# Attention heads on TensorE in another order: maxima turned first, one burst of eight V tiles, row sums, then scores

## The chip, the cores and the metric

The kernel runs on one core of a Trainium2 chip. The metric is the device time in microseconds (us) of one launch. Three runs of the kernel before gave 2721.84 to 2722.26 us, median 2722.21 us. The profiled execution took 2721.03 us.

## What is computed

The input x holds 8 sequences of 1024 tokens of width 512. A layer norm, an 8-head attention with heads of 64, an output projection with a second layer norm, and then a gated channel mix follow one another. The change touches the attention alone:

```python
qk = x @ W_qk + b_qk                       # 8 heads of 64, q and k
v = (x @ W_v + b_v).reshape(b, s, H, D_HEAD)
sim = jnp.einsum('bihd,bjhd->bhij', q, k) * scale
attn = jax.nn.softmax(sim, axis=-1)
o = jnp.einsum('bhij,bjhd->bihd', attn, v)
```

Arithmetic is float32 in effect: operands are split into a high part and a rest, so one projection step is three products.

## The kernel before, in words

The program is two passes: the attention writes its output, split into high part and rest, to scratch memory, and the mix pass reads it. Each engine has its own instruction stream, written out by hand, and waits on semaphores. There is no planner: the order is that of the code. 64 heads (8 sequences of 8) go one after the other.

For a head, TensorE does this, each a matmul of 512 columns except where said:

- `project_qk`: 12 matmuls for each half of q and k, into the one bank `ps_misc`. ScalarE writes the high parts (`store_qk_hi`, two instructions, L591 and L592), VectorE the rests (`store_qk_lo`, two instructions, L403 and L405), and SyncE copies halves between partitions by DMA.
- `rows`: 16 matmuls (L780), each half a key range for one tile of queries, whose maxima VectorE reduces (`reduce_max`, L417). They alternate between two banks, so matmul j waits until the reduce of matmul j-2 is done. After the sixteenth reduce `join_max` (L423) makes the negated maxima of the head.
- `turn_max` (L786): one small transpose of the maxima into a row. ScalarE copies it (L597) and SyncE places it by DMA as the 65th row of `qB` (`place_max_row`), which the scores need.
- `scores`: for each of 8 key tiles four matmuls (L800, L801), two banks in turn. ScalarE takes the exponential (L623), into one buffer of eight tiles. Scores of tile j wait for the exponential of tile j-2.
- `p_at_v`: a burst over four key tiles (L812), in which the two halves of the queries use the two halves of the array's columns; the trace shows 16 records for it, in 8 pairs that start together.
- `sum_rows` (L822): four records, after GpSimd has added the eight probability tiles (seven adds of L320 and L324).

Heads overlap: while head h does its scores, its successor h+1 gets `rows` and its second q/k half, and h+2 its first half. In the kernel before, the first burst of head h stands among its own scores, the second at the start of head h+1, ahead of the row sums and `turn_max`.

Four kinds of head differ in what else they carry. Places 1 to 5 are plain. Place 6 (turning) also transposes part of the next sequence's input. Place 7 (early V) transposes the rest and makes four V tiles of the next sequence, place 0 (late V) the other four. The last sequence has plain heads up to place 6 and then a final head.

Of the kernel before, what the change touches and what calls it, by code (L numbers as in the profile page):

```python
# [26 lines left out]
KC = C // P  # L27
# [26 lines left out]
def attention_pass(nc, x, w_qk, b_qk, w_v, b_v, w_out, w_r, spare, stage, o_hi_scratch, o_lo_scratch, inv_scratch, ln1_stats,  # L54
                   ident):
    with ExitStack() as ctx:
# [137 lines left out]
        with nc.Block() as block:  # L194

            @block.sync
            def _(sp):
# [51 lines left out]
                def head(b, h, last):  # L249
# [37 lines left out]
            def _(pool):  # L287
# [55 lines left out]
                pool.wait_ge(wv_hi_done, 1)  # L343
                pool.tensor_tensor(wv_lo[:, :, :], wv_raw, f32(wv_hi[:, :, :]), ALU.subtract).then_inc(wv_lo_done, 1)
# [22 lines left out]
            def _(dve):  # L367
# [95 lines left out]
                def plain_head(b, h, last):  # L463
# [99 lines left out]
            def _(act):  # L563
# [85 lines left out]

                def scaling_head(b, h):  # L650
                    store_qk_hi(b, h + 1, 0)
                    store_max_row(b, h)
                    store_sums(b, h - 1)
                    store_o(b, h - 1)
                    store_o_hi(b, h - 2)
                    store_qk_hi(b, h + 1, 1)
                    exponent(b, h, 0, 4)
# [10 lines left out]
                def turning_head(b, h):  # L668
                    store_qk_hi(b, h + 1, 0)
                    store_max_row(b, h)  # L670
                    store_sums(b, h - 1)
                    store_o(b, h - 1)
# [19 lines left out]
                def early_v_head(b, h):  # L692
                    store_qk_hi(b, h + 1, 0)
                    store_max_row(b, h)
# [3 lines left out]
                    store_o(b, h - 1)  # L698
# [27 lines left out]
            def _(pe):  # L726
# [116 lines left out]
                for i in range(3):  # L843
                    project_qk(0, 1, 0, 4 * i, 4 * i + 4)
                    rows(0, 0, 12 + i, 13 + i)
                rows(0, 0, 15, 16)

                def begin_head(b, h):

                    if h >= 1:  # L850
                        p_at_v(b, h - 1, 4)
                        sum_rows(b, h - 1, 8 * b + h + 1)
                    turn_max(b, h)

                def plain_head(b, h, last):
                    begin_head(b, h)
                    free_of_qk(b, h + 1, 0)
                    project_qk(b, h + 1, 1, 0, 4)
                    rows(b, h + 1, 0, 1)
                    project_qk(b, h + 1, 1, 4, 8)  # L860
# [13 lines left out]
                    scores(b, h, 4, 5)  # L874
                    rows(b, h + 1, 8, 10)
                    scores(b, h, 5, 6)
                    p_at_v(b, h, 0)
                    rows(b, h + 1, 10, 12)
                    scores(b, h, 6, 7)
                    rows(b, h + 1, 12, 13)  # L880
                    if more:
                        project_qk(b, h + 2, 0, 4, 8)
                    rows(b, h + 1, 13, 14)
                    scores(b, h, 7, 8)
                    rows(b, h + 1, 14, 15)
                    if more:
                        project_qk(b, h + 2, 0, 8, 12)
                    rows(b, h + 1, 15, 16)

                def late_v_head(b, h):  # L890
                    bb = b + h // HEADS
                    begin_head(b, h)
                    free_of_qk(b, h + 1, 0)
                    project_qk(b, h + 1, 1, 0, 4)
                    rows(b, h + 1, 0, 1)
                    project_qk(b, h + 1, 1, 4, 8)
                    rows(b, h + 1, 1, 2)
                    project_qk(b, h + 1, 1, 8, 12)
                    rows(b, h + 1, 2, 3)
                    if h == 0:  # L900
                        free_of_v(0, 3)
                    scores(b, h, 0, 1)
                    rows(b, h + 1, 3, 4)
                    scores(b, h, 1, 3)
                    rows(b, h + 1, 4, 6)
                    scores(b, h, 3, 4)
                    rows(b, h + 1, 6, 7)
# [8 lines left out]
                    p_at_v(b, h, 0)  # L916
# [8 lines left out]
                    rows(b, h + 1, 14, 15)  # L925
                    free_of_v(bb, 7)
                    project_qk(b, h + 2, 0, 0, 12)
                    rows(b, h + 1, 15, 16)

                def turning_head(b, h):  # L930
# [28 lines left out]
                    p_at_v(b, h, 0)  # L959
# [7 lines left out]
                    rows(b, h + 1, 12, 13)  # L967
                    project_qk(b, h + 2, 0, 4, 8)
                    rows(b, h + 1, 13, 14)
                    project_qk(b, h + 2, 0, 8, 12)  # L970
                    rows(b, h + 1, 14, 16)

                def early_v_head(b, h):
# [37 lines left out]
                    project_qk(b, h + 2, 0, 0, 12)  # L1011
                    rows(b, h + 1, 15, 16)

# [538 lines left out]
```

## Time and profile before

| | before |
|---|---|
| median of three runs | 2722.21 us |
| profiled execution, its own time | 2721.03 us |
| its span, first to last instruction | 2719.2 us |
| TensorE busy | 2625.8 us (97%) |
| VectorE, ScalarE, GpSimd busy | 1631.3, 1290.6, 1521.1 us |
| mean granted TensorE clock | 0.989 |

The span is the time from the first to the last instruction; 1.8 us of the profiled time lie around it. A matmul's end in the profile is modelled, so a busy TensorE is not one at its peak: how dense it works is read from the starts of its instructions in the timeline, which lists instructions in order of time.

### The profile page before, as it was taken

The page shows a single profiled execution, that of the slowest core. Times are in us where ns is not written, and L with a number is a line of the kernel's source. Part 1 is how long each engine was busy: PE and PEld are TensorE (multiplying, and loading weights), DVE is VectorE, ACT ScalarE, POOL GpSimd, SP SyncE. Part 2 cuts the span into 40 slices and gives each one's busy share as a digit, 9 for nine tenths or more (in the row PEclk, how much of TensorE's full clock was granted, in tenths as well). Part 3 has the DMA queues.
Part 4 walks back from the last instruction along what each step waited for, and adds up shares of the span by engine and source line. Part 5 has one row for each costly group of instructions (what it writes and reads, how often), then busy time and mean ns, then how long its engine had stood idle before and what let it go on. Part 6 is the DMA issues. An engine that isn't in the chain of part 4 may idle for free. (4 is left out here: it accounts for less than half of the span.)

```text
span 2719.2 us, 31997 instructions
## 1 busy us (share of the span) xinstructions
PE 2625.8 (97%) x11376; PEld 1782.0 (66%) x11376; DVE 1631.3 (60%) x2679; ACT 1290.6 (47%) x1833; POOL 1521.1 (56%) x819
## 2 busy tenths in 40 slices
PE   6999999999999999999999999999579999999999
PEld 5655656665565666556556666665358888888887
DVE  7555455456545545654554555455278787878785
ACT  3345346335534634553463455344245555555554
POOL 3576477567647756764775676577323333333333
PEclk9999999999999999999999999999779999999999
DMA  2222122122112212211221221122322222222220
GB/s 97 63 47 51 36 78 53 42 71 55 44 38 75 55 40 71 57 42 48 66 55 40 70 60 39 40 50 79 122 90 99 85 96 89 93 92 89 96 77 32
DMA packets 108410, 178.32 MB, mean 66 GB/s; under 512 B 22401, under 2 KB 22913, under 8 KB 108289
## 3 DMA queue, kind: packets, MB, share of 16 engines
q1 hardware_dynamic: 108288, 176.75, 22.5%
q8 instruction: 71, 1.16, 0.2%
q14 instruction: 51, 0.41, 0.0%
HBM read 92.02 MB, written 50.59 MB: 52 GB/s over the span
## 5 line engine op out<-in xcount | busy, mean ns | idle before, releaser
L417 DVE TENSOR_REDUCE half_max<-ps_max 128x1 f32<-128x512 f32 x1024 | 680.3, 687 | 549.7 <-PE ps_max L780 543.4
L324 POOL TENSOR_TENSOR acc<-acc,probs 128x1024 f32<-128x1024 f32 x384 | 914.0, 2380 | 157.5 <-ACT probs L623 109.2
L623 ACT ACTIVATE probs<-ps_st 128x1024 f32<-128x1024 f32 x512 | 522.0, 1023 | 591.8 <-PE ps_st L801 589.6
L812 PE MATMUL ps_o<-probs,v 128*64 128x512 f32 x2048 | 467.7, 598 | 0.0
L800 PE MATMUL ps_st<-qA,kA 128*128 128x512 f32 x1024 | 415.3, 406 | 13.9 <-DMA qB<-max_row 9.4
L801 PE MATMUL ps_st<-qB,kB 65*128 65x512 f32 x1024 | 408.2, 399 | 0.0
L780 PE MATMUL ps_max<-kA,qA 128*128 128x512 f32 x1024 | 386.8, 416 | 3.7 <-issue 1.4
L320 POOL TENSOR_TENSOR acc<-probs 128x1024 f32<-128x1024 f32 x64 | 152.8, 2387 | 287.6 <-ACT probs L623 287.6
L812 PEld LDWEIGHTS ps_o<-probs,v 128*64 128x64 f32 x2048 | 135.6, 136 | 265.4 <-issue 236.5
L780 PEld LDWEIGHTS ps_max<-kA,qA 128*128 128x128 f32 x1024 | 188.6, 188 | 138.6 <-issue 63.5
L800 PEld LDWEIGHTS ps_st<-qA,kA 128*128 128x128 f32 x1024 | 194.7, 190 | 82.3 <-ACT probs L623 32.7
L801 PEld LDWEIGHTS ps_st<-qB,kB 65*128 65x128 f32 x1024 | 194.7, 190 | 40.9
L739 PE MATMUL ps_misc<-xT_hi,wqk_lo 128*128 128x512 f32 x508 | 206.4, 406 | 12.8 <-DVE wqk_lo L450 9.3
L335 POOL TENSOR_TENSOR oT<-oT,spare 128x512 fp32r<-128x512 f32 x64 | 82.3, 1286 | 223.4 <-ACT spare L615 223.4
L739 PE MATMUL ps_misc<-xT_lo,wqk_hi 128*128 128x512 f32 x508 | 201.2, 396 | 0.0
L739 PE MATMUL ps_misc<-xT_hi,wqk_hi 128*128 128x512 f32 x508 | 201.0, 396 | 0.0
L591 ACT ACTIVATE kA<-ps_misc,bqk 64x512 fp32r<-64x512 f32 x127 | 86.6, 682 | 205.1 <-PE ps_misc L739 199.5
L410 DVE TENSOR_TENSOR v<-ps_misc,bv 128x512 f32<-128x512 f32 x60 | 41.5, 692 | 186.0 <-PE ps_misc L748 186.0
L403 DVE SCALAR_TENSOR_TENSOR kA<-ps_misc,bqk,kA 64x512 fp32r<-64x512 f32 x127 | 96.0, 756 | 66.3 <-ACT qA L592 66.0
L1453 PE MATMUL bank<-mix_wout_hi,o_lo 128*128 128x512 f32 x256 | 102.8, 402 | 22.5 <-DMA o_lo<-o_lo_scratch 19.1
L597 ACT ACTIVATE max_row<-ps_max 8x128 fp32r<-8x128 f32 x64 | 17.0, 266 | 225.7 <-PE ps_max L786 225.7
L1212 POOL TENSOR_TENSOR rstd_y<-mv_y,eps 128x4 f32<-128x4 f32 x16 | 3.2, 202 | 205.6 <-DVE mv_y L1257 205.6
(174 smaller groups left out, 4629.6 us busy)
## 6 DMA issues: line engine op xcount, KB each, us to landing
stage<-in_L_attn_x_dram SPq DMA_DIRECT2D x32, 512.0 KB, 5.8
qA<-qA SPq DMA_DIRECT2D x128, 128.0 KB, 2.3
kB<-kA SPq DMA_DIRECT2D x128, 128.0 KB, 2.4
o_hi_scratch<-spare SPq DMA_DIRECT2D x128, 128.0 KB, 2.3
o_lo_scratch<-oT SPq DMA_DIRECT2D x128, 128.0 KB, 2.4
o_hi<-o_hi_scratch SPq DMA_DIRECT2D x16, 1024.0 KB, 5.4
o_lo<-o_lo_scratch SPq DMA_DIRECT2D x16, 1024.0 KB, 7.7
xc<-in_L_attn_x_dram SPq DMA_DIRECT2D x16, 1024.0 KB, 5.2
```

The source lines that it names most:

```text
L320: pool.tensor_tensor(acc[:, :], probs[:, 0, :], probs[:, 1, :], ALU.add).then_inc(acc_done, 1)
L324: pool.tensor_tensor(acc[:, :], acc[:, :], probs[:, j, :], ALU.add).then_inc(acc_done, 1)
L403: dve.scalar_tensor_tensor(kA[i][0:DH, cols], ps[DH:P, :], bqk[DH:P, hd:hd + 1], f32(kA[i][DH:P, cols]), ALU.add, ALU.subtract).then_inc(k ...
L417: dve.tensor_reduce(half_max[:, r, kh:kh + 1], ps_max[(j + 1) % 2][:, :], AX_X, ALU.max).then_inc(max_done, 1)
L591: act.activation(kA[i][DH:P, cols], ps[DH:P, :], ACT.Identity, bias=bqk[DH:P, hd:hd + 1])
L623: act.activation(probs[:, j, :], ps_st[j % 2][:, :], ACT.Exp).then_inc(exp_done, 1)
L739: ins = pe.matmul(ps[:, :], w[:, kc, h % HEADS, :, :].rearrange("p s d -> p (s d)"), xt[:, kc, cols], start=(n == 0), stop=(n == 11))
L780: pe.matmul(ps_max[(j + 1) % 2][:, :], qA[h % 2][:, r * P:(r + 1) * P], kA[h % 2][:, kh * HALF:(kh + 1) * HALF], start=True, stop=True).th ...
L800: pe.matmul(ps_st[j % 2][:, cols], kA[h % 2][:, tile], qA[h % 2][:, cols], start=True, stop=False)
L801: ins = pe.matmul(ps_st[j % 2][:, cols], kB[h % 2][:, tile], qB[h % 2][:, cols], start=False, stop=True)
L812: ins = pe.matmul(ps_o[half * DH:(half + 1) * DH, :], v[:, j, hd * DH:(hd + 1) * DH], probs[:, j, half * HALF:(half + 1) * HALF], start=(j ...
L1453: ins = pe.matmul(out, a[:, kc, a_cols], b[:, kc, b_cols], start=(i == 0), stop=(i == len(prods) - 1))
```

## The change

The order of the attention's instructions changes on every engine; their number and shapes do not. On TensorE, `begin_head` now starts with `turn_max`, then does both bursts of the head before in one (all eight tiles; for place 0 only the last four, since place 7 still does its own first four inside), then the row sums. A common `front` puts the first scores directly behind the sums and spaces the next scores between projection steps and rows. The end of a plain head has two projection matmuls behind the last row. VectorE does `invert_sums` ahead of the second `store_qk_lo`. ScalarE copies the maxima first, then the q/k high part, the output and the sums, and in a plain head takes two exponentials ahead of the second q/k half. SyncE places the maxima ahead of the q/k copy. GpSimd gets one more wait at the start of the program: it makes the rest of W_v only after VectorE has made the rests of W_qk.

```diff
@@ SyncE, head
+                    place_max_row(b, h)
                     if has_next(b, h, 1, last):
                         copy_qk(b, h + 1, 0)
-                    place_max_row(b, h)
@@ GpSimd, once at the start
                 pool.wait_ge(wv_hi_done, 1)
+                pool.wait_ge(wq_lo_done, KC)
                 pool.tensor_tensor(wv_lo[:, :, :], wv_raw, f32(wv_hi[:, :, :]), ALU.subtract).then_inc(wv_lo_done, 1)
@@ VectorE, plain_head
                     reduce_max(b, h + 1, 0, 3)
-                    store_qk_lo(b, h + 1, 1)
-                    reduce_max(b, h + 1, 3, 4)
                     if h >= 1:
                         invert_sums(b, h - 1)
-                    reduce_max(b, h + 1, 4, 16)
+                    store_qk_lo(b, h + 1, 1)
+                    reduce_max(b, h + 1, 3, 16)
@@ ScalarE, plain_head (the other kinds alike in their first lines)
+                    store_max_row(b, h)
                     if more:
                         store_qk_hi(b, h + 1, 0)
-                    store_max_row(b, h)
                     if h >= 1:
+                        store_o(b, h - 1)
                         store_sums(b, h - 1)
-                        store_o(b, h - 1)
                     if h >= 2:
                         store_o_hi(b, h - 2)
+                    exponent(b, h, 0, 2)
                     if more:
                         store_qk_hi(b, h + 1, 1)
-                    exponent(b, h, 0, TT)
+                    exponent(b, h, 2, TT)
@@ TensorE
                 def begin_head(b, h):
 
+                    turn_max(b, h)
                     if h >= 1:
+                        if h % HEADS != 0:
+                            p_at_v(b, h - 1, 0)
                         p_at_v(b, h - 1, 4)
                         sum_rows(b, h - 1, 8 * b + h + 1)
-                    turn_max(b, h)
-
-                def plain_head(b, h, last):
+
+                def front(b, h):
                     begin_head(b, h)
+                    if h == 0:
+                        free_of_v(b, 3)
+                    scores(b, h, 0, 1)
                     free_of_qk(b, h + 1, 0)
                     project_qk(b, h + 1, 1, 0, 4)
                     rows(b, h + 1, 0, 1)
+                    scores(b, h, 1, 2)
                     project_qk(b, h + 1, 1, 4, 8)
                     rows(b, h + 1, 1, 2)
                     project_qk(b, h + 1, 1, 8, 12)
                     rows(b, h + 1, 2, 3)
-                    scores(b, h, 0, 1)
+                    scores(b, h, 2, 3)
                     rows(b, h + 1, 3, 4)
-                    scores(b, h, 1, 3)
-                    rows(b, h + 1, 4, 6)
                     scores(b, h, 3, 4)
-                    rows(b, h + 1, 6, 8)
+                    rows(b, h + 1, 4, 5)
+
+                def plain_head(b, h, last):
+                    front(b, h)
+                    scores(b, h, 4, 5)
+                    rows(b, h + 1, 5, 6)
...
                     scores(b, h, 7, 8)
-                    rows(b, h + 1, 14, 15)
+                    rows(b, h + 1, 13, 15)
                     if more:
-                        project_qk(b, h + 2, 0, 8, 12)
+                        project_qk(b, h + 2, 0, 8, 10)
                     rows(b, h + 1, 15, 16)
+                    if more:
+                        project_qk(b, h + 2, 0, 10, 12)
@@ TensorE, late_v_head (its front is now the common one)
+                    front(b, h)
+                    rows(b, h + 1, 5, 7)
...
-                    rows(b, h + 1, 14, 15)
+                    rows(b, h + 1, 14, 16)
                     free_of_v(bb, 7)
                     project_qk(b, h + 2, 0, 0, 12)
-                    rows(b, h + 1, 15, 16)
@@ TensorE, turning_head
                     rows(b, h + 1, 6, 7)
-                    p_at_v(b, h, 0)
                     rows(b, h + 1, 7, 9)
                     scores(b, h, 6, 7)
...
                     scores(b, h, 7, 8)
-                    rows(b, h + 1, 12, 13)
+                    rows(b, h + 1, 12, 14)
                     project_qk(b, h + 2, 0, 4, 8)
-                    rows(b, h + 1, 13, 14)
+                    rows(b, h + 1, 14, 16)
                     project_qk(b, h + 2, 0, 8, 12)
-                    rows(b, h + 1, 14, 16)
@@ TensorE, early_v_head
-                    project_qk(b, h + 2, 0, 0, 12)
+                    project_qk(b, h + 2, 0, 0, 4)
                     rows(b, h + 1, 15, 16)
+                    project_qk(b, h + 2, 0, 4, 12)
```

Two places show how instructions move. First TensorE at the seam between two plain heads, from the last row of maxima (`ps_max<-kA,qA`) to the transpose of the maxima (`ps_max<-ident,neg_max`). Before:

```order
L739 MATMUL ps_misc<-xT_hi,wqk_hi 128x512
L780 MATMUL ps_max<-kA,qA 128x512 [waits max_done]
L812 MATMUL ps_o<-probs,v 64x512 [waits exp_done]
...
L812 MATMUL ps_o<-probs,v 64x512
L822 MATMUL ps_max<-acc,ones 64x512 [waits acc_done,neg_max_done]
L822 MATMUL ps_max<-acc,ones 64x512
L786 MATMUL ps_max<-ident,neg_max 8x128 [waits neg_max_done]
L739 MATMUL ps_misc<-xT_hi,wqk_lo 128x512 [waits q_lo_done]
```

and after:

```order
L782 MATMUL ps_max<-kA,qA 128x512 [waits max_done] x2
L741 MATMUL ps_misc<-xT_hi,wqk_hi 128x512
L741 MATMUL ps_misc<-xT_hi,wqk_lo 128x512
L782 MATMUL ps_max<-kA,qA 128x512 [waits max_done]
L741 MATMUL ps_misc<-xT_lo,wqk_hi 128x512
L741 MATMUL ps_misc<-xT_hi,wqk_hi 128x512
L788 MATMUL ps_max<-ident,neg_max 8x128 [waits neg_max_done]
L814 MATMUL ps_o<-probs,v 64x512 [waits exp_done,o_copied]
```

Before, a burst of four V tiles stands between the last row and the first instruction that waits for the joined maxima; now two projection matmuls stand there.

Second, VectorE in a plain head, from the rest of q/k's first half through the sixteen reduces to the join. Before:

```order
L403 SCALAR_TENSOR_TENSOR kA<-ps_misc,bqk,kA 64x512 [waits qk_hi_done]
L405 SCALAR_TENSOR_TENSOR qB<-ps_misc,bqk,qA 64x512
L417 TENSOR_REDUCE half_max<-ps_max 128x1 [waits rows_done]
L427 RECIPROCAL inv_sq<-sums_sq 32x32 [waits sums_in]
L417 TENSOR_REDUCE half_max<-ps_max 128x1 [waits rows_done] x12
L423 TENSOR_REDUCE neg_max<-half_max 128x8 [waits max_done]
```

and after:

```order
L428 RECIPROCAL inv_sq<-sums_sq 32x32 [waits sums_in]
L404 SCALAR_TENSOR_TENSOR kA<-ps_misc,bqk,kA 64x512 [waits qk_hi_done]
L406 SCALAR_TENSOR_TENSOR qB<-ps_misc,bqk,qA 64x512
L418 TENSOR_REDUCE half_max<-ps_max 128x1 [waits rows_done] x13
L424 TENSOR_REDUCE neg_max<-half_max 128x8 [waits max_done]
```

The reciprocal has moved ahead of the two q/k rests; thirteen reduces follow them as before.

## Rows read from the trace of the kernel before

**Rows 1.** The page: span, and each engine's busy time

```profile
span 2719.2 us, 31997 instructions
PE 2625.8 (97%) x11376; PEld 1782.0 (66%) x11376; DVE 1631.3 (60%) x2679; ACT 1290.6 (47%) x1833; POOL 1521.1 (56%) x819
```

**Rows 2.** TensorE's waits, longest first: us in total, times, longest

```profile
PE ps_st L800 <- DMA qB<-max_row: 9.4, 8, 2.4
PE ps_misc L739 <- DVE wqk_lo L450: 9.3, 1, 9.3
PE ps_max L822 <- POOL acc L324: 6.3, 2, 4.2
```

**Rows 3.** Timeline of TensorE, one plain head: start, duration in us, instruction, count

```profile
408.66 0.27 PE L786 MATMUL ps_max<-ident,neg_max 128*8 128x128 f32 x1
...
414.35 0.40 PE L801 MATMUL ps_st<-qB,kB 65*128 65x512 f32 x1
414.80 0.50 PE L800 MATMUL ps_st<-qA,kA 128*128 128x512 f32 x1
...
417.62 0.51 PE L780 MATMUL ps_max<-kA,qA 128*128 128x512 f32 x1
417.96 0.39 PE L739 MATMUL ps_misc<-xT_hi,wqk_lo 128*128 128x512 f32 x1
418.19 0.39 PE L739 MATMUL ps_misc<-xT_lo,wqk_hi 128*128 128x512 f32 x1
...
420.99 0.40 PE L801 MATMUL ps_st<-qB,kB 65*128 65x512 f32 x1
...
425.47 0.40 PE L800 MATMUL ps_st<-qA,kA 128*128 128x512 f32 x1
...
429.90 0.39 PE L780 MATMUL ps_max<-kA,qA 128*128 128x512 f32 x1
430.22 3.65 PE L812 MATMUL ps_o<-probs,v 128*64 128x512 f32 x16
433.70 1.03 PE L822 MATMUL ps_max<-acc,ones 128*64 128x512 f32 x4
434.66 0.27 PE L786 MATMUL ps_max<-ident,neg_max 128*8 128x128 f32 x1
```

**Rows 4.** Timeline of VectorE in the same head, its idle time in brackets

```profile
413.87 0.76 DVE L403 SCALAR_TENSOR_TENSOR kA<-ps_misc,bqk,kA 64x512 fp32r<-64x512 f32 x1 [0.49 <-ACT qA L592]
...
415.33 0.67 DVE L417 TENSOR_REDUCE half_max<-ps_max 128x1 f32<-128x512 f32 x1
...
416.27 1.29 DVE L417 TENSOR_REDUCE half_max<-ps_max 128x1 f32<-128x512 f32 x2
...
430.33 0.69 DVE L417 TENSOR_REDUCE half_max<-ps_max 128x1 f32<-128x512 f32 x1 [0.47 <-PE ps_max L780]
431.05 0.17 DVE L423 TENSOR_REDUCE neg_max<-half_max 128x8 f32<-128x16 f32 x1
```

**Rows 5.** Timeline of ScalarE in the same head

```profile
412.46 0.68 ACT L591 ACTIVATE kA<-ps_misc,bqk 64x512 fp32r<-64x512 f32 x1 [1.75 <-PE ps_misc L739]
```

**Rows 6.** Timeline of GpSimd in the same head

```profile
418.49 14.98 POOL L324 TENSOR_TENSOR acc<-acc,probs 128x1024 f32<-128x1024 f32 x6
```

**Rows 7.** Timeline of TensorE and VectorE in a turning head

```profile
474.47 0.40 PE L780 MATMUL ps_max<-kA,qA 128*128 128x512 f32 x1
...
474.74 1.28 DVE L417 TENSOR_REDUCE half_max<-ps_max 128x1 f32<-128x512 f32 x2
```

**Rows 8.** VectorE's W_qk rests (min/median/max ns), and GpSimd's W_v rest

```profile
L450 DVE SCALAR_TENSOR_TENSOR wqk_lo<-probs,wqk_hi x4: 678/1232/4976, 20.4 to 23.3; 128x512 fp32r<-128x512 f32 x4
...
22.69 5.00 POOL L344 TENSOR_TENSOR wv_lo<-probs,wv_hi 128x2048 fp32r<-128x2048 f32 x1 [0.51 <-ACT wv_hi L630]
```

**Rows 9.** Last two heads: TensorE's transpose, GpSimd's first add of the last

```profile
1881.01 0.27 PE L786 MATMUL ps_max<-ident,neg_max 128*8 128x128 f32 x1
...
1914.53 2.39 POOL L320 TENSOR_TENSOR acc<-probs 128x1024 f32<-128x1024 f32 x1 [4.22 <-ACT probs L623]
```

More of the change, by code:

```diff
@@ L637, in plain_head @@
                 def plain_head(b, h, more):
+                    store_max_row(b, h)
                     if more:
                         store_qk_hi(b, h + 1, 0)
-                    store_max_row(b, h)
                     if h >= 1:
+                        store_o(b, h - 1)
                         store_sums(b, h - 1)
-                        store_o(b, h - 1)
                     if h >= 2:
                         store_o_hi(b, h - 2)
+                    exponent(b, h, 0, 2)
                     if more:
                         store_qk_hi(b, h + 1, 1)
-                    exponent(b, h, 0, TT)
+                    exponent(b, h, 2, TT)
                 def scaling_head(b, h):
+                    store_max_row(b, h)
                     store_qk_hi(b, h + 1, 0)
-                    store_max_row(b, h)
+                    store_o(b, h - 1)
                     store_sums(b, h - 1)
-                    store_o(b, h - 1)
                     store_o_hi(b, h - 2)
+                    exponent(b, h, 0, 2)
                     store_qk_hi(b, h + 1, 1)
-                    exponent(b, h, 0, 4)
+                    exponent(b, h, 2, 4)
                     keep_stats(b + 1)
@@ L668, in turning_head @@
                 def turning_head(b, h):
+                    store_max_row(b, h)
                     store_qk_hi(b, h + 1, 0)
-                    store_max_row(b, h)
+                    store_o(b, h - 1)
                     store_sums(b, h - 1)
-                    store_o(b, h - 1)
                     store_o_hi(b, h - 2)
@@ L692, in early_v_head @@
                 def early_v_head(b, h):
+                    store_max_row(b, h)
                     store_qk_hi(b, h + 1, 0)
-                    store_max_row(b, h)
+                    store_o(b, h - 1)
                     store_sums(b, h - 1)
@@ L842, in _ @@
                 free_of_qk(0, 0, 0)
-                for i in range(3):
-                    project_qk(0, 1, 0, 4 * i, 4 * i + 4)
-                    rows(0, 0, 12 + i, 13 + i)
+                rows(0, 0, 12, 13)
+                project_qk(0, 1, 0, 0, 4)
+                rows(0, 0, 13, 15)
+                project_qk(0, 1, 0, 4, 8)
                 rows(0, 0, 15, 16)
+                project_qk(0, 1, 0, 8, 12)
                 def begin_head(b, h):
+                    turn_max(b, h)
                     if h >= 1:
+                        if h % HEADS != 0:
+                            p_at_v(b, h - 1, 0)
                         p_at_v(b, h - 1, 4)
                         sum_rows(b, h - 1, 8 * b + h + 1)
-                    turn_max(b, h)
-                def plain_head(b, h, last):
+                def front(b, h):
                     begin_head(b, h)
+                    if h == 0:
+                        free_of_v(b, 3)
+                    scores(b, h, 0, 1)
                     free_of_qk(b, h + 1, 0)
@@ L873, in plain_head @@
                         project_qk(b, h + 2, 0, 0, 4)
-                    scores(b, h, 4, 5)
+                    rows(b, h + 1, 6, 8)
+                    scores(b, h, 5, 6)
                     rows(b, h + 1, 8, 10)
-                    scores(b, h, 5, 6)
-                    p_at_v(b, h, 0)
-                    rows(b, h + 1, 10, 12)
-                    scores(b, h, 6, 7)
-                    rows(b, h + 1, 12, 13)
                     if more:
                         project_qk(b, h + 2, 0, 4, 8)
-                    rows(b, h + 1, 13, 14)
+                    rows(b, h + 1, 10, 11)
+                    scores(b, h, 6, 7)
+                    rows(b, h + 1, 11, 13)
                     scores(b, h, 7, 8)
-                    rows(b, h + 1, 14, 15)
+                    rows(b, h + 1, 13, 15)
                     if more:
-                        project_qk(b, h + 2, 0, 8, 12)
+                        project_qk(b, h + 2, 0, 8, 10)
                     rows(b, h + 1, 15, 16)
+                    if more:
+                        project_qk(b, h + 2, 0, 10, 12)
                 def late_v_head(b, h):
                     bb = b + h // HEADS
[L892 to L907, printed above, removed]
+                    front(b, h)
+                    rows(b, h + 1, 5, 7)
                     free_of_qk(b, h + 1, 1)
@@ L966, in turning_head @@
                     scores(b, h, 7, 8)
-                    rows(b, h + 1, 12, 13)
+                    rows(b, h + 1, 12, 14)
                     project_qk(b, h + 2, 0, 4, 8)
-                    rows(b, h + 1, 13, 14)
+                    rows(b, h + 1, 14, 16)
                     project_qk(b, h + 2, 0, 8, 12)
-                    rows(b, h + 1, 14, 16)
                 def early_v_head(b, h):
```

3 lines of the change are left out of this document (removed).

## The prediction, as put on record before the run

> **What bounds the kernel now.** I read the page first, then TensorE's waits, then the timelines of one plain head, engine by engine. The page shows TensorE busy for 97% of the span and no other engine above 60% [rows 1]. The waits that the profile names come to little: 9.4 us for the DMA of the maxima, in eight places, 9.3 us once at the start, 6.3 us for GpSimd's sums at the end [rows 2]. So the bound is TensorE's stream, and the question is how dense it is. In a plain head the transposes of the maxima stand at 408.66 and 434.66: 26.0 us [rows 3]. From 418.19 to 420.99 stand twelve steps, 0.233 us each, and a V burst takes 3.48 us from its first pair to the sums, 0.43 us a pair [rows 3]. A plain head has 72 matmuls of 512 columns (24 projection, 16 rows, 32 scores), 16.8 us, and 18 pairs (16 V, 2 sums), 7.7 us: 24.5 us. So only 1.5 us of 26.0 are gaps. Nothing in the change takes work away; it can only trade these gaps for others.
>
> **The gaps that go, in a plain head.** From the last score before a burst (420.99) to the first after it (425.47) pass 4.48 us [rows 3]. Three ordinary steps and eight pairs are 4.14, so going into and out of a burst costs 0.34 us, and one of two such switches goes. Scores of tile 2 now start 0.45 us behind their forerunner instead of 0.23 (414.35 to 414.80) [rows 3], a wait for the first exponential, and a released matmul delays its follower by 0.1 more (417.62 to 417.96 is 0.34) [rows 3]: 0.3 us, gone, as the new order spaces scores 0, 1 and 2. The wait of the first row for the copied sums goes too, since scores and four projection steps (1.9 us) now precede it. Left of the 1.5 us is one switch with the transpose, which I take at 0.4.
>
> The Trainium skill, "TensorE: Matmul & The Clock Gate", section "Architectural detail: the array is 16× 32×32, not 1× 128×128", says that TensorE can pull weight loads ahead of running matmuls. By that alone a burst's edge would be free and joining two bursts would save nothing, which over the program makes the change some 20 us dearer than the sum below; the measured 0.34 us speaks against it here.
>
> **The gaps that come, in a plain head.** VectorE's chain decides. A row's reduce starts 0.43 us after the row (429.90 to 430.33), the join 0.72 after that and lasts 0.17 [rows 3, 4]. So the transpose may start some 1.38 us after the last row (0.06 for the signal). Before, a burst of 3.5 us lay between. Now the row itself and two projection steps do, 0.70 us: TensorE waits 0.7 us in every plain head, and V behind it.
>
> The rows stall too. Count from the first scores behind the sums. The second q/k half ends at 5.4, ScalarE needs 1.37 for its two instructions (0.68 each [rows 5]), so VectorE's first rest starts at 6.8, ends at 7.6, and the second holds it until 8.27 (413.87 to 415.33 is 1.46 [rows 4]). Row 4 is due at 7.5 and waits for that first rest: 0.1 and 0.1 refill. Row 5 is due at 8.9 and needs reduce 3, which runs 8.27 to 8.95: another 0.2. After that two rows stand between scores, twice followed directly by two more. A pair of reduces takes 1.29 us [rows 4], so from a pair's first row to the next pair's second must pass 0.43 + 1.29 + 0.06 = 1.78 us, and the seven steps in between give 1.63. Rows 9 and 14 wait 0.15 each, with refill 0.25. Sum of the row stalls 0.9 us. Row 15 then starts at 17.1, its reduce at 17.5, and the transpose runs at 18.5, 1.65 us of stalls in all. The head: 24.5 + 0.4 + 1.65 = 26.5 us, 0.5 us more. The bounds: without any row stall 0.4 us less than before, with every switch at its old price and 0.3 us of restart at V's first pair 0.8 more. I take 0.5, since each row stall follows from durations of one trace; 40 plain heads (five in each sequence): +20 us.
>
> **Other heads.** Turning, seven: begin_head aside, its order is the old one until the sixth scores. Row 6 started at 474.47 and reduces 5 and 6 ran from 474.74 for 1.28 us together [rows 7]; behind it stood a burst. Now rows 7 and 8 stand there and wait for those reduces, until 475.5 and 476.1, and the next scores start at 476.4 instead of 475.2: 1.2 us. Rows 14 and 15 stand together ahead of four projection steps, so the join ends 0.43 + 1.29 + 0.17 + some 0.1 = 2.0 us after row 14 and 1.4 are covered; with row 15's own stall that adds 0.8. One switch and smaller gaps give back 0.7: +1.3 us a head, +9 together (0 to +14).
> Late V, eight: rows 4, 5 and 6 stand together straight behind the q/k rests; row 5 waits for reduce 3, here 1.0 us, row 6 for reduce 4 behind the reciprocal, 0.6, and rows 14 and 15 cost 0.6; a switch, scores 2 and row 0 give back 1.0. +1.2 us, +10 (0 to +15). Twelve projection steps cover the join.
> Early V, seven: the scores come soon after the transpose and wait for the maxima's DMA. Of the 9.4 us [rows 2] the last head has 2.4, so 1.0 us each with 0.1 refill. The transpose now precedes by 8 us of V and sums: −1.1 each, −8. Eight projection steps behind row 15 cover its join.
>
> **Start and end.** One of VectorE's four W_qk rests takes 4.98 us, another 0.68, and the long one lies at 23.3, beside GpSimd's W_v rest, 22.69 to 27.69 [rows 8]. TensorE waits for it [rows 2]. With GpSimd held back it should end near 23.9, 4.3 us sooner. W_v's rest then runs until 29 and is needed after 24 projection steps, 7 us behind 24.1: hidden. −4.3 us (0 to −4.5). In sequence 0 the first scores now wait for their DMA, which the sooner transpose pays.
> The Trainium skill, "GPSIMD Engine Reference", section "1. Specifications", says that GpSimd shares its SBUF interfaces with VectorE, in contention with two-input VectorE instructions and those in a two-port mode. By it the small bias scaling, now beside W_v's rest, could be held until 29 and the first q/k copy by about 0.5 us; a sum with it would lose that.
> End: the last head's adds begin at 1914.53, 33.5 us after the transpose of the head before [rows 9]. Now that head has no burst inside, takes 17.2 us to its transpose and 8.0 to its last sum, and exponential 1 ends 3.4 later: 28.6. No wait for sums, none for the maxima. The tail hangs on these adds: −4.8 us (−2 to −6).
> GpSimd's adds take 17.5 us a head (14.98 for six [rows 6]); they begin at 4.4 and end at 22, the sums come at 25.6, so it does not bound. The mix pass does not change.
>
> Sum: +20 + 9 + 10 − 8 − 4 − 5 = +22 us on the profiled 2721.0 us: 2743 us. The median of the runs stands 1.2 us above the profiled one, which is inside the error.
>
> **Rivals.**
> 1. The row stalls do not come, because VectorE keeps up. For it: its reduces in the second half of a head idle 0.47 us before each [rows 4] in the kernel before. Against it: those stand alone between four-step groups, where the new order has pairs. Then a plain head gains 0.4, turning and late heads come out even, early heads, start and end as above: −16 − 8 − 9, about 2688 us. Chance 0.13. With half of the stalls the two sides balance and nothing is seen: 0.09.
> 2. Restart after the transpose costs more: V's weights aren't loaded while the transpose waits, and a switch follows straight on a stall, 0.3 us over my 0.15. At 62 heads +19 us, 2762 us. Chance 0.15.
> 3. Forecast, join and rows both exposed: 2743 us, 0.63. It ends slower; the deciding point is the join's 1.38 us against what stands behind the last row, and 0.7 us are short.
>
> 0.2% or 5.4 us is about what a measurement here tells from no change. Faster 0.14, same 0.09, slower 0.77. Range 2722 to 2762: from the balance of gaps to the costly restart.
>
> **What would show it.** TensorE's waits should list the transpose with some 0.7 us for VectorE's joined maxima in about 48 heads, and plain heads 26.5 us apart. Rows should wait for reduces about 2 to 4 times a head. The 9.4 us for the maxima's DMA should fall to about 3, the 9.3 us at the start to about 5. If plain heads stand under 26.0 us apart, or rows 9 and 14 start on time, the row term is wrong. If the transpose waits much less than 0.7 us, the join term is.

## The result, and the profile after

The changed kernel took 2758.3 us, median of four runs (2757.71 to 2760.37), against 2722.24 us for the kernel before on the same chip: ratio 1.0132, 95% interval 1.0117 to 1.0147. It is slower by 36 us, clear of the interval; forecast were 2743 us, slower by 21, range 2722 to 2762. The profiled execution was the slowest of the four, 2760.37 us, 39.3 us above that of before.

The page after, beside [rows 1]: TensorE's share fell by a point, and no engine has new work.

```profile
span 2758.6 us, 31999 instructions
PE 2640.1 (96%) x11376; PEld 1796.3 (65%) x11376; DVE 1619.7 (59%) x2679; ACT 1306.8 (47%) x1833; POOL 1521.6 (55%) x819
```

TensorE's waits after, beside [rows 2] (total us, times, longest):

```profile
PE ps_max L788 <- DVE neg_max L424: 23.1, 48, 1.0
...
PE ps_max L782 <- DVE half_max L418: 16.5, 34, 0.9
...
PE ps_misc L741 <- DVE wqk_lo L451: 5.0, 1, 5.0
PE ps_max L824 <- POOL acc L324: 4.8, 1, 4.8
...
PE ps_st L802 <- DMA qB<-max_row: 2.4, 1, 2.4
```

The longest waits left out here and in [rows 2] lie in the mix pass (18.9 and 17.3 us, before 19.1 and 17.3) and in the first layer norm (9.7 in both), and hardly moved. The two top lines are new but for one wait of 1.4 us for the join. The transpose of the maxima waits for the join in 48 heads, 0.48 us each as idle time; in the plain head below it is 0.69 counted from start to start, since a modelled matmul end covers the rest. The 34 waits of rows for reduces lie in late V heads (17), turning heads (14) and the last plain one (3); in the other plain heads the rows are held for less than the list shows, and one has to read their starts. What was to go went: the DMA of the maxima from 9.4 to 2.4 us, the start from 9.3 to 5.0.

One plain head in TensorE's timeline, beside [rows 3]:

```profile
398.47 0.50 PE L782 MATMUL ps_max<-kA,qA 128*128 128x512 f32 x1
398.80 0.40 PE L802 MATMUL ps_st<-qA,kA 128*128 128x512 f32 x1
...
399.84 0.50 PE L782 MATMUL ps_max<-kA,qA 128*128 128x512 f32 x1
400.17 0.39 PE L741 MATMUL ps_misc<-xT_hi,wqk_lo 128*128 128x512 f32 x1
...
406.69 0.89 PE L782 MATMUL ps_max<-kA,qA 128*128 128x512 f32 x2
407.42 0.39 PE L741 MATMUL ps_misc<-xT_hi,wqk_hi 128*128 128x512 f32 x1
407.65 0.40 PE L741 MATMUL ps_misc<-xT_hi,wqk_lo 128*128 128x512 f32 x1
407.88 0.48 PE L782 MATMUL ps_max<-kA,qA 128*128 128x512 f32 x1
408.21 0.39 PE L741 MATMUL ps_misc<-xT_lo,wqk_hi 128*128 128x512 f32 x1
408.44 0.39 PE L741 MATMUL ps_misc<-xT_hi,wqk_hi 128*128 128x512 f32 x1
409.36 0.27 PE L788 MATMUL ps_max<-ident,neg_max 128*8 128x128 f32 x1 [0.53 <-DVE neg_max L424]
409.56 1.08 PE L814 MATMUL ps_o<-probs,v 128*64 128x512 f32 x4
```

A matmul that starts on time lasts 0.39 or 0.40 us here, one that was held 0.48 to 0.50, and its follower comes after 0.33 instead of 0.23. Rows 4 and 5 (398.47, 399.84) are held. The pair at 406.69 and its follower at 407.42 take 0.73 us where 0.47 would do. From the last projection step to the transpose pass 0.92 us instead of 0.23.

VectorE in the same head shows who holds them:

```profile
397.65 0.76 DVE L404 SCALAR_TENSOR_TENSOR kA<-ps_misc,bqk,kA 64x512 fp32r<-64x512 f32 x1 [0.25 <-ACT qA L592]
398.44 0.74 DVE L406 SCALAR_TENSOR_TENSOR qB<-ps_misc,bqk,qA 64x512 fp32r<-64x512 f32 x1
...
405.74 3.36 DVE L418 TENSOR_REDUCE half_max<-ps_max 128x1 f32<-128x512 f32 x5 [0.48 <-PE ps_max L782]
409.13 0.17 DVE L424 TENSOR_REDUCE neg_max<-half_max 128x8 f32<-128x16 f32 x1
```

The first q/k rest ends at 398.41 and releases row 4 at 398.47. The last five reduces run without a gap, and the join behind them ends at 409.30, 0.06 us ahead of the transpose.

Sums over all heads of a kind, each from the first instruction behind one head's sums to the one behind the next's, read from the two timelines (the first late V head stands under the start, with its 1.2 us of the forecast):

| stretch | before | after | measured | forecast |
|---|---|---|---|---|
| 40 plain heads | 1040.2 | 1064.8 | +24.5 (26.0 to 26.6 each) | +20 |
| 7 turning heads | 205.6 | 215.4 | +9.8 (29.4 to 30.8) | +9 |
| 7 late V heads after the first | 261.0 | 272.1 | +11.1 (37.3 to 38.7) | +8 |
| 7 early V heads | 280.3 | 274.7 | −5.6 (40.0 to 39.2) | −8 |
| start and first head | 93.9 | 95.7 | +1.9 | −3 |
| last two heads | 71.6 | 69.7 | −2.0 | −5 |
| output and mix pass | 766.6 | 766.2 | −0.4 | 0 |

### The profile page after: what moved, and what is told of

It is laid out like the page before. It is cut to its first block and busy times, and to the rows that moved or that the text cites. A ratio compares the mean times of both kernels' runs of the same rounds, so it can differ in the third digit from the quotient of the medians.

```text
span 2758.6 us, 31999 instructions
## 1 busy us (share of the span) xinstructions
PE 2640.1 (96%) x11376; PEld 1796.3 (65%) x11376; DVE 1619.7 (59%) x2679; ACT 1306.8 (47%) x1833; POOL 1521.6 (55%) x819
## 5 line engine op out<-in xcount | busy, mean ns | idle before, releaser
L814 PE MATMUL ps_o<-probs,v 128*64 128x512 f32 x2048 | 457.0, 597 | 0.0
L782 PE MATMUL ps_max<-kA,qA 128*128 128x512 f32 x1024 | 407.7, 426 | 23.2 <-DVE half_max L418 16.5
L814 PEld LDWEIGHTS ps_o<-probs,v 128*64 128x64 f32 x2048 | 141.2, 137 | 266.7 <-issue 259.7
L610 ACT ACTIVATE oT<-ps_o 128x512 f32<-128x512 f32 x63 | 37.6, 597 | 316.7 <-PE ps_o L814 316.7
L1449 PE MATMUL bank<-mix_wout_hi,o_lo 128*128 128x512 f32 x256 | 102.9, 402 | 22.3 <-DMA o_lo<-o_lo_scratch 18.9
L741 PEld LDWEIGHTS ps_misc<-xT_hi,wqk_lo 128*128 128x128 f32 x508 | 96.4, 190 | 35.3 <-issue 11.1
```

Source lines behind the costliest of these rows:

```text
L741: ins = pe.matmul(ps[:, :], w[:, kc, h % HEADS, :, :].rearrange("p s d -> p (s d)"), xt[:, kc, cols], start=(n == 0), stop=(n == 11))
L782: pe.matmul(ps_max[(j + 1) % 2][:, :], qA[h % 2][:, r * P:(r + 1) * P], kA[h % 2][:, kh * HALF:(kh + 1) * HALF], start=True, stop=True).th ...
L814: ins = pe.matmul(ps_o[half * DH:(half + 1) * DH, :], v[:, j, hd * DH:(hd + 1) * DH], probs[:, j, half * HALF:(half + 1) * HALF], start=(j ...
L1449: ins = pe.matmul(out, a[:, kc, a_cols], b[:, kc, b_cols], start=(i == 0), stop=(i == len(prods) - 1))
```

## Experiments

Ten kernels ran. Medians are given with the median of the kernel before in the same job.

**The start alone.** On the kernel before:

```diff
                 pool.wait_ge(wv_hi_done, 1)
+                pool.wait_ge(wq_lo_done, KC)
```

> The kernel before with one edit: GpSimd makes the rest of W_v only after VectorE's rests of W_qk. Theory A (the two engines disturb each other, and the rest of the change has nothing to do with the start): VectorE's longest W_qk rest falls from 4.98 us to 0.68, TensorE's first projection starts at 24.1 instead of 28.4 us, but more of its steps run at 0.43 us instead of 0.23, some 7 of them, so 4.3 us less 1.4: about 3 us faster than before, 2719 us. Theory B (W_v's rest is then late, or the gain is lost at the first head): 2722 us, no difference.

2719.4 us against 2723.6, ratio 0.9986 (0.9976 to 0.9995). The longest W_qk rest fell from 4.98 us [rows 8] to 1.78, and the first projection started at 24.1. It was expected at 0.68; the second of the four still starts beside another GpSimd instruction (20.98, GpSimd's from 20.37 to 22.22). Eleven steps behind the start ran at the slow pace of 0.43 us where the kernel before had 7, and six more at 53.4. Theory A; of the two parts of the change that were tried alone on the kernel before (this and the joined bursts), only this one helps.

**The transpose in the middle of the burst.** On the changed kernel:

```diff
-                    turn_max(b, h)
-                    if h >= 1:
-                        if h % HEADS != 0:
-                            p_at_v(b, h - 1, 0)
+                    if h >= 1 and h % HEADS != 0:
+                        p_at_v(b, h - 1, 0)
+                    turn_max(b, h)
+                    if h >= 1:
                         p_at_v(b, h - 1, 4)
```

> The changed kernel with turn_max moved behind the first four V tiles of the burst (place 0 as it was). Theory A (the changed kernel's transpose waits 0.7 us for the join because only two projection steps stand behind the last row): the wait vanishes in 40 plain heads, one more head of the last sequence and seven turning ones, a burst cut by the transpose may cost up to one switch of 0.34 us; so 0.35 to 0.7 us a head, plain heads 26.3 to 25.9 us apart, 17 to 33 us faster than the changed kernel: 2725 to 2741 us. Theory B (TensorE is held by something else there, V or VectorE's backlog, and only the name of the wait changes): 26.6 us a head, 2758 us.

2741.4 us against 2723.6, 17 us under the changed kernel. Plain heads stand 26.20 us apart. TensorE's timeline:

```profile
406.65 0.60 PE L814 MATMUL ps_o<-probs,v 128*64 128x512 f32 x2
407.18 0.27 PE L788 MATMUL ps_max<-ident,neg_max 128*8 128x128 f32 x1
407.38 0.65 PE L814 MATMUL ps_o<-probs,v 128*64 128x512 f32 x2
```

The transpose is not held, and no wait for joined maxima is left in the list of waits; cutting the burst costs 0.3 us of the 0.7. The join term is shown: its cause is what stands behind the last row.

**Half a reduce.** On the changed kernel, where `reduce_max` reads `ps_max[(j + 1) % 2][:, 0:HALF // 2]` and so leaves out half of each row:

> The changed kernel, in which each maximum is taken over the first 256 of a row's 512 columns only (the maxima are then not over all keys). Theory A (the row stalls are VectorE's pair of reduces against seven TensorE steps): a reduce falls from 0.69 to about 0.42 us, the waits of rows 9 and 14 with their refill (0.5 us a plain head) vanish, row 5's too (0.2), and the join's falls from 0.69 to about 0.4; plain heads 25.6 to 25.8 us apart, 35 to 50 us faster than the changed kernel, 2708 to 2723 us. Theory B (the stalls come with pairs of row matmuls or of banks on TensorE itself): the rows start as before, only the join gains 0.27 us, some 12 us, 2746 us.

2695.3 us against 2723.6. Plain heads stand 25.65 us apart, as theory A says; rows 9 and 14 start on time, and row 5 too:

```profile
391.16 0.62 PE L782 MATMUL ps_max<-kA,qA 128*128 128x512 f32 x2
391.62 0.39 PE L741 MATMUL ps_misc<-xT_hi,wqk_hi 128*128 128x512 f32 x1
...
393.30 0.27 PE L788 MATMUL ps_max<-ident,neg_max 128*8 128x128 f32 x1 [0.25 <-DVE neg_max L424]
```

The pair (0.62 us, follower after 0.46) has its plain step, and the transpose is held 0.42 us from start to start instead of 0.69. The total fell below the range because I had counted plain heads only: turning and late V heads lost 1.1 us each too (16 us), the last two 3.0, and the first head 5.9, of which 2.7 are the clock, which did not fall there in this trace. The row stalls are VectorE's, not the banks' or the row matmuls'.

**Plain heads spaced.** On the changed kernel, same work, from row 6 on:

```diff
-                        project_qk(b, h + 2, 0, 0, 4)
-                    rows(b, h + 1, 6, 8)
-                    scores(b, h, 5, 6)
-                    rows(b, h + 1, 8, 10)
+                        project_qk(b, h + 2, 0, 0, 2)
+                    rows(b, h + 1, 6, 7)
                     if more:
-                        project_qk(b, h + 2, 0, 4, 8)
+                        project_qk(b, h + 2, 0, 2, 4)
+                    rows(b, h + 1, 7, 8)
+                    half_scores(b, h, 5, 0)
+                    rows(b, h + 1, 8, 9)
+                    half_scores(b, h, 5, 1)
+                    rows(b, h + 1, 9, 10)
...
                     rows(b, h + 1, 15, 16)
                     if more:
-                        project_qk(b, h + 2, 0, 10, 12)
+                        project_qk(b, h + 2, 0, 7, 12)
```

(`half_scores` is two of a key tile's four matmuls.)

> The changed kernel with plain heads put otherwise from the seventh row on: single rows with two steps of projection or scores between them instead of pairs with four, and five projection steps behind row 15. Same work. Theory A (stalls are the pairs and the short cover of the join): of the plain head's 2.1 us of gaps go the waits of rows 9, 14 and 15 with refill, 0.6, and the join's 0.7; plain heads 25.3 to 25.5 us apart, 40 times 1.2 us, 48 us faster than the changed kernel: 2710 us, below the kernel before. Theory B (VectorE as a whole is too slow for sixteen rows in what a burst of eight tiles leaves, so the waits only move): plain heads stay above 26.2 us, over 2740 us.

2708.8 us against 2723.6, ratio 0.9948 (0.9932 to 0.9965): faster than the kernel before, 50 us under the changed one. Plain heads: 25.47 us. Behind the last row:

```profile
395.43 0.50 PE L782 MATMUL ps_max<-kA,qA 128*128 128x512 f32 x1
395.77 0.40 PE L741 MATMUL ps_misc<-xT_lo,wqk_hi 128*128 128x512 f32 x1
...
396.70 0.40 PE L741 MATMUL ps_misc<-xT_hi,wqk_hi 128*128 128x512 f32 x1
396.94 0.27 PE L788 MATMUL ps_max<-ident,neg_max 128*8 128x128 f32 x1
```

Five steps take the join's 1.4 us without a gap (396.70 to 396.94). The work is that of the changed kernel, so 1.15 us of a plain head were order alone: 0.69 the join, the rest the rows.

**One burst alone.** On the kernel before, `begin_head` does both bursts and then sums and transpose, and the first burst goes from the middle of plain, late V and turning heads:

```diff
                     if h >= 1:
+                        if h % HEADS != 0:
+                            p_at_v(b, h - 1, 0)
                         p_at_v(b, h - 1, 4)
...
-                    p_at_v(b, h, 0)
```

> The kernel before with one part of the change alone: the first four V tiles of a head join the other four at the start of the next head (place 7 keeps its own), the transpose stays behind the sums, all rows and scores stay where they were. Theory A (a join behind a burst is free, and what costs is each place where a pair of rows follows a pair after four steps): a plain head saves a switch of 0.34 us and gains one such place, rows 8 and 9 to 10 and 11, 0.25: 25.9 us; a turning head gets the 1.2 us waits of rows 7 and 8 that the changed kernel has (measured 0.77 and 0.46 there) less the switch, 30.3 us; late V about even. In all 722 and 2000: 2717 to 2724 us, about as before. Theory B (the burst in the middle of a head is what VectorE needs to catch up, and merging it is itself the loss): plain heads 26.4 us or more, over 2738 us.

2724.1 us against 2723.6, ratio 1.0004 (0.9994 to 1.0013): no difference, as theory A says. Plain heads 25.96, turning 30.1, late V 36.9 us. Merging the bursts is no loss in itself; with it, one new place where a pair follows a pair eats most of the switch that it saves (0.71 us from the pair to its follower, where 0.47 would do):

```profile
397.21 0.88 PE L780 MATMUL ps_max<-kA,qA 128*128 128x512 f32 x2
397.92 0.39 PE L800 MATMUL ps_st<-qA,kA 128*128 128x512 f32 x1
```

**All heads spaced.** The spaced kernel, with turning and late V heads done alike (their rows single, V projection in thirds and halves, VectorE's order to match):

```diff
-                    rows(b, h + 1, 5, 7)
+                    half_scores(b, h, 4, 0)
                     free_of_qk(b, h + 1, 1)
-                    project_v(bb, 4)
-                    scores(b, h, 4, 5)
-                    rows(b, h + 1, 7, 9)
+                    project_v(bb, 4, 0, 3)
+                    rows(b, h + 1, 5, 6)
+                    project_v(bb, 4, 3, 6)
+                    rows(b, h + 1, 6, 7)
...
```

> The changed kernel with plain heads spaced as in the run before it, and turning and late V heads too: single rows with one to four steps between, V projection in thirds and halves around them, five steps behind the last row of a turning head; VectorE's order follows. Same work. Theory A (the same row and join stalls explain the 1.4 us that each of these heads lost): turning heads from 30.8 to 28.9 to 29.3 us, late V heads from 38.65 to 36.5 to 37.0, together 23 to 30 us less than the run with plain heads alone, about 2682 us. Theory B (these heads are held by ScalarE's and VectorE's other work for the next sequence): they stay within 0.5 us of 30.8 and 38.65, 2704 us.

2684.2 us against 2723.6, ratio 0.9858 (0.9842 to 0.9875). Late V heads fell to 36.5 us as expected, turning heads to 29.8, 0.5 us short of it. The three waits ahead of their row 6 are left, as in the kernel before, and the new order adds one: its first projection step behind row 6 starts 0.28 us late (468.06 to 468.57, where 0.23 is the step), 0.15 us after VectorE has ended the rest of the turned input that it needs (467.73 to 468.42). This version beats both kernels, the changed one by 74 us.

**The second q/k half sooner.** On the kernel with all heads spaced (and `exponent(b, h, 0, 1)` for `exponent(b, h, 0, 2)` on ScalarE):

```diff
                     rows(b, h + 1, 0, 1)
-                    scores(b, h, 1, 2)
                     project_qk(b, h + 1, 1, 4, 8)
                     rows(b, h + 1, 1, 2)
                     project_qk(b, h + 1, 1, 8, 12)
+                    scores(b, h, 1, 2)
```

> The kernel of the run before with the second scores behind the third group of projection steps instead of the first, and on ScalarE one exponential instead of two ahead of the second q/k half. Same work. Theory A (rows 4 and 5 wait for VectorE's second q/k rest, 0.4 us a plain head with refill): the rest ends 0.9 us sooner, both waits go, GpSimd's adds start 2 us later and still end before the sums: plain heads 25.1 us, late V heads 0.5 to 1 us less, 18 to 24 us less in all, about 2661 us. Theory B (GpSimd's adds then end last): the sums wait for them, plain heads 25.5 us or more.

A miss: 2689.6 us against 2723.6, 5 us above the kernel with all heads spaced. Rows 4 and 5 do start on time, and plain heads still grew from 25.46 to 25.60. A later second exponential holds scores of tile 3 by 0.2 us and 0.1 refill (408.47 to 409.14 with one row between), and GpSimd's adds now end last, as theory B says in part: the sums start 0.12 us late (400.75 to 401.31, where 0.43 is the step).

```profile
400.75 0.60 PE L814 MATMUL ps_o<-probs,v 128*64 128x512 f32 x2
401.31 1.08 PE L824 MATMUL ps_max<-acc,ones 128*64 128x512 f32 x4
...
408.47 0.40 PE L803 MATMUL ps_st<-qB,kB 65*128 65x512 f32 x1
408.70 0.40 PE L782 MATMUL ps_max<-kA,qA 128*128 128x512 f32 x1
409.14 0.50 PE L802 MATMUL ps_st<-qA,kA 128*128 128x512 f32 x1
```

**A filler in the first head's idle time.** On the changed kernel, ten more matmuls between transpose and first scores:

```diff
+                    if isinstance(b, int) and b == 0 and h == 0:
+                        pe.wait_ge(q_lo_done, 2)
+                        for n in range(10):
+                            pe.matmul(ps_o[:, :], wv_hi[:, 0, 0:P], xT_hi[:, 0, 0:HALF], start=True, stop=True)
                     scores(b, h, 0, 1)
```

> The changed kernel with ten matmuls of 512 columns more in the first head, into an unused bank, between the transpose and the first scores, where TensorE idles 2.7 us for the DMA of the maxima. Theory A (that idle time costs TensorE its full clock: some 14 steps at 0.43 us instead of 0.23 follow): the filler fits into the wait, the steps behind it run at 0.23, 2.7 us less, 2755.6 us. Theory B (the clock falls for another reason, or would fall later): no change, 2758.3 us, or the filler's 2.3 us on top.

Inconclusive by time: 2759.5 us against 2723.6, ratio 1.0136 (1.0119 to 1.0153). In the trace the first head, from its transpose to the end of its sums, took 41.2 us instead of 43.9, as theory A says; but that profile had three later stretches of the attention at the lower clock (789, 1274 and 1940), that of the changed kernel two (1276 and 1941).

**Row 4 between the halves of scores 4.** On the kernel with all heads spaced:

```diff
-                    rows(b, h + 1, 4, 5)
...
-                    scores(b, h, 4, 5)
+                    half_scores(b, h, 4, 0)
+                    rows(b, h + 1, 4, 5)
+                    half_scores(b, h, 4, 1)
```

> The kernel with all heads spaced, and row 4 put between the two halves of scores 4 in plain and late V heads instead of ahead of them. Same work. Theory A (what is left of row stalls is VectorE's second q/k rest, which row 4 reaches 0.1 us and row 5 0.2 us too soon; shifting them by two steps costs at most one wait of scores 4 for exponential 2): plain heads from 25.46 to 25.2 to 25.35 us, 4 to 10 us less, 2674 to 2680 us. Theory B (the wait only passes to scores 4 and its follower in full): 25.46 us, no difference.

2684.4 us against 2723.3, plain heads 25.46: no difference, theory B. Rows 4 and 5 start on time, and scores 4 are held 0.2 and 0.1 us for exponential 2 instead.

**The filler again, where nothing else blurs it.** The same ten matmuls on the kernel with all heads spaced:

> The kernel with all heads spaced and the ten extra matmuls in the first head's idle 2.7 us. Theory A (TensorE falls to its lower clock behind that idle time, 14 steps of 0.43 instead of 0.23 us): 2.7 us less than the spaced kernel, of which the trace shows the first head; the median 0.9 to 2.7 us lower, 2681.5 to 2683 us, since here no other stretch at the lower clock in late V heads blurs it. Theory B: no difference.

2683.8 us against 2723.3, ratio 0.9856 (0.984 to 0.9873); 0.4 us under the run without, less than expected and less than a comparison here can tell. The two traces differ as theory A says: the granted clock from 55 to 60 is 0.50 without the filler and 1.00 with it, and the first head takes 42.1 and 39.3 us from its transpose to the end of its sums. Without the filler:

```profile
54.62 0.77 PE L802 MATMUL ps_st<-qA,kA 128*128 128x512 f32 x1 [2.42 <-DMA qB<-max_row]
55.19 0.63 PE L803 MATMUL ps_st<-qB,kB 65*128 65x512 f32 x1
55.62 0.63 PE L802 MATMUL ps_st<-qA,kA 128*128 128x512 f32 x1
```

and with it:

```profile
51.74 2.57 PE L868 MATMUL ps_o<-xT_hi,wv_hi 128*128 128x512 f32 x10
54.34 0.47 PE L802 MATMUL ps_st<-qA,kA 128*128 128x512 f32 x1
54.65 0.40 PE L803 MATMUL ps_st<-qB,kB 65*128 65x512 f32 x1
```

The fall is not regular: of the seven kernels here that idle these 2.7 us without a filler, two show 13 steps at 0.43 us behind it, two show 7, and three none. So it costs 0 to 2.7 us in one trace, and medians hide it. The two traces with the filler show none either, but with three of seven free of it anyway, that does not show that the filler keeps the clock up. Why the same idle time sometimes lowers the clock stays open.

## Why the prediction was right, and where it missed

- **Direction and mechanism** were right: gaps traded for gaps, the join exposed behind the last row, rows held by VectorE. Plain heads: forecast 26.5, measured 26.6. The stalls are the forecast ones: row 4 held 0.10 and 0.10 refill, row 5 0.09 and 0.10, rows 9 and 14 0.15 and 0.10 each, the transpose 0.69. Not counted was row 15's refill (407.88 to 408.21), 0.1 us. The experiments with half a reduce, the moved transpose and the spaced heads show cause by cause that these are it. The terms add up to 26.55, 0.55 us more than before, which I rounded to 0.5; with the refill the term of the plain heads was 4.5 us short.
- **Turning heads** as forecast: rows 7 and 8 start at 485.53 and 486.22, held 0.77 and 0.46 us by reduces that run on without a gap. +9.8 for +9.
- **Late V heads**: held as forecast, 1.1 us at row 5 and 0.6 at row 6, and another 0.6 at rows 14 and 15; in the trace after, one of these heads then ran 8 steps at 0.43 us, 1.5 us more (granted clock 0.50 from 1276 to 1279):

```profile
1274.90 0.49 PE L782 MATMUL ps_max<-kA,qA 128*128 128x512 f32 x1 [0.88 <-DVE half_max L418]
1275.70 0.69 PE L782 MATMUL ps_max<-kA,qA 128*128 128x512 f32 x1 [0.30 <-DVE half_max L418]
1276.19 0.63 PE L750 MATMUL ps_misc<-wv_hi,xT_lo 128*128 128x512 f32 x1
1276.62 0.63 PE L750 MATMUL ps_misc<-wv_lo,xT_hi 128*128 128x512 f32 x1
```

- **Early V heads** gained 0.8 us, not 1.1. The DMA wait went; behind it row 1 is now held 0.6 us, which the wait had covered before. Row 1 starts at 504.19 in the trace after, 0.11 us behind the end of VectorE's rest of the turned input (503.40 to 504.08), which waits for ScalarE's copies of it (502.17 and 502.66). These copies are no later than before (the first starts 0.70 us behind the first turn, before 0.85): it is row 1 that now comes sooner. What is late next when this stall goes was a step that the sum needed.
- **The step that failed: start and first head**, −3 forecast, +1.9 measured. The first part held (first projection at 24.1, [rows 8]'s 4.98 us rest down to at most 1.78). What failed is that in sequence 0 the sooner transpose pays for the DMA wait, which put that wait at nothing. It is not paid: no V burst stands ahead of this head's transpose in either kernel, so there was none to be moved behind it, and it comes 27.7 us behind the first projection, before 26.9 (six of its steps more ran at the slow pace told below). Before:

```profile
55.26 0.27 PE L786 MATMUL ps_max<-ident,neg_max 128*8 128x128 f32 x1 [1.35 <-DVE neg_max L423]
56.82 0.50 PE L739 MATMUL ps_misc<-xT_hi,wqk_lo 128*128 128x512 f32 x1 [1.29 <-DVE qB L405]
```

and after:

```profile
51.80 0.27 PE L788 MATMUL ps_max<-ident,neg_max 128*8 128x128 f32 x1
54.49 0.77 PE L802 MATMUL ps_st<-qA,kA 128*128 128x512 f32 x1 [2.42 <-DMA qB<-max_row]
55.05 0.63 PE L803 MATMUL ps_st<-qB,kB 65*128 65x512 f32 x1
```

From the transpose to the next instruction pass 2.70 us instead of 1.56: 1.1 us more. The filler run says the same: with no steps at the lower clock behind the wait, the first head still took 41.2 us from its transpose to the end of its sums, before 38.6, and only 1.4 of these 2.6 us are what every late V head lost. The sum also left out the clock. Behind the idle 2.7 us TensorE ran 13 steps at 0.43 us, 2.6 us more (granted clock 0.50 from 55 to 60; before, 1.00 from 54 to 58). Behind the start it ran six more such steps than before, 1.2 us; for these the granted clock reads 1.00 in both traces, and 0.50 in that of the start alone, so the cause of these six is not shown.
- **The last two heads**: −2.0 for −4.8. The last sequence's head 6 took 18.1 us to its transpose, not 17.2: with no first q/k half left to project, rows stand closer and are held more, and the transpose waits 0.99 us. V behind it then ran four pairs at up to 0.85 us instead of 0.43 (granted clock 0.50 from 1942 to 1944), so 9.8 us to the end of the sums, not 8.0. The exponential came 3.4 us later, as forecast.
- **Rival 2** (a costly restart at V) did not come: from transpose to V pass 0.20 us (409.36 to 409.56), for 0.15. The result lies near its 2762 us by other causes: nearly every stretch came out dearer than forecast, 17 us in all, and the range held because it left room for this rival. Rival 1 (VectorE keeps up) is refuted by the held rows of the plain head above and, in turning and late V heads, by the 16.5 us of waits for reduces.
- **Two rules.** Cutting a burst with one transpose cost 0.3 us in the run that did it, so here a burst's edge is not free. By the Trainium skill, "TensorE: Matmul & The Clock Gate", section "Architectural detail: the array is 16× 32×32, not 1× 128×128", weight loads can be pulled ahead of running matmuls; by that alone the edge would have cost nothing. VectorE's last W_qk rest took 4.98 us beside GpSimd's W_v rest and 0.68 with that held back. By the Trainium skill, "GPSIMD Engine Reference", section "1. Specifications", VectorE's two-input instructions contend with GpSimd, and the trace agrees. What I drew from it for the bias scaling had no case: it ran at 23.85, before GpSimd's instruction began at 24.07.

## What to carry to other kernels

When the bound engine is 94% dense already, look at each wait that a reordering moves and write down what now stands between producer and consumer: here the join needs 1.4 us from the start of the last row, and the row with two steps behind it gave 0.7. Producers that feed two alternating buffers want single steps evenly spaced by the consumer's pace (0.6 to 0.7 us a reduce), not pairs. These two together, with the work unchanged, turned a loss of 36 us into a gain of 39 us against the kernel before.

## What the runs showed of the hardware

- A held matmul costs its wait and 0.1 us more: its follower starts after 0.33 instead of 0.23 us, in the plain heads of every kernel whose timeline is shown here.
- Going into and out of a burst whose matmuls each use half of the array's columns cost 0.34 us together ([rows 3]), and a small transpose inside one 0.3 us (the run with the transpose in the middle).
- TensorE's clock can fall to the lower of its two levels, 1.2 GHz (granted clock 0.50), behind short idle times, and it does not fall each time. In the first head it fell behind 2.7 us in four of seven traces. The three traces with the transpose still behind the sums (the kernel before, the start alone, one burst alone) idle as long ahead of the last head's scores, and it fell in all three, for 11 to 14 steps; in two of the three it also fell behind 1.3 us in the first head. Behind two waits of 1.1 and 0.6 us it fell in 6 of the 32 late V heads that have them, for 7 or 8 steps, and behind 0.99 us ahead of the last sequence's V in the changed kernel. The granted clock over the whole span hardly shows it (0.987 for 0.989).
- A W_qk rest of VectorE (two inputs) that starts well inside a two-input instruction of GpSimd ends only about 0.5 us after it: 4.98 us in the trace before (23.26 to 28.24, GpSimd's to 27.69) and 1.78 (20.95 to 22.73, GpSimd's to 22.19), where the others take 0.68. GpSimd's W_v rest takes 5.00 us so, and 4.56 by itself in the trace after.
